# Last weighed sums of a softmax attention copied out of PSUM by VectorE instead of ScalarE

## What was changed

In both attentions the copies of groups 6 and 7 (two halves each, 4 of 16 copies) are made by VectorE. `arrange` books them on VectorE's clock, at 540 instead of 480 ns, and leaves them out of ScalarE's order; the order of TensorE's work behind them follows from that. VectorE's part at the end becomes: division of the first batch, copies of group 6, division of groups 4 to 6, then for each half of group 7 its copy and its division.

```diff
+COPIED_LATE = GROUPS - 2
...
             ready, g, half = waiting_copy.pop(0)
-            act = max(act, ready, turn_at.get((g - 1, half), 0.0)) + 480
-            copied[g, half] = act + ACT_TAIL + TO_PE
-            act_order.append(("copy", g, half))
-            waiting_turn.append((act + ACT_TAIL + TO_PE, g, half))
+            if g >= COPIED_LATE:
+                assert not todo_max and not todo_rows
+                dve = max(dve, ready, turn_at.get((g - 1, half), 0.0)) + 540
+                copied[g, half] = dve + DVE_TAIL + TO_PE
+            else:
+                act = max(act, ready, turn_at.get((g - 1, half), 0.0)) + 480
+                copied[g, half] = act + ACT_TAIL + TO_PE
+                act_order.append(("copy", g, half))
+            waiting_turn.append((copied[g, half], g, half))
...
-            for item in SIDE_ORDER:
-                side(item)
-            for n, (g0, g1, t0, t1) in enumerate(SHARES):
+            def copy_sums(g, half):
+                dve.wait_ge(weighed.sem, weighed.at(units_through(g, half)))
+                dve.wait_ge(scores_ready.sem, scores_ready.at(bank_of["turn", g - 1, half] + 1))
+                dve.tensor_copy(sums[:, half, :], sums_ps[:, :]).then_inc(sums_copied.sem, 1)
+
+            def divide(n):
+                g0, g1, t0, t1 = SHARES[n]
...
+            for item in SIDE_ORDER:
+                side(item)
+            divide(0)
+            for g in range(COPIED_LATE, GROUPS - 1):
+                for half in range(HALVES):
+                    copy_sums(g, half)
+            divide(1)
+            for half in range(HALVES):
+                copy_sums(GROUPS - 1, half)
+                divide(2 + half)
```

## The computation

```python
att = jnp.einsum('bhqd,bhkd->bhqk', q, k) * (1.0 / math.sqrt(D))
att = jnp.where(causal, att + slopes * rel, -jnp.inf)      # seventh block
att = jax.nn.softmax(att, axis=-1)
y = jnp.einsum('bhqk,bhkd->bhqd', att, v)
return y.transpose(0, 2, 1, 3).reshape(B, T, C) @ w_proj.T
```

## Baseline

| | us |
|---|---|
| median of 3 runs (lowest to highest) | 1111.75 (1110.2 to 1115.16) |
| the profiled execution, its own time | 1110.01 |
| span in its profile | 1108.3 |
| busy in it: TensorE, VectorE, ScalarE | 938.2, 693.5, 593.0 |

### One profiled run, no edit

One profiled execution on the slowest core, in us unless ns is written; L12 is line 12 of the kernel. 1 busy time (PEld: TensorE's weight loads), 2 busy tenths in 40 slices (PEclk: granted clock), 3 DMA queues, 4 the chain that ended last, 5 costly groups with the idle time before them and its releaser, 6 DMA issues. The chain is left out here.

```text
span 1108.3 us, 18081 instructions
## 1 busy us (share of the span) xinstructions
PE 938.2 (85%) x6684; PEld 475.6 (43%) x6684; DVE 693.5 (63%) x1503; ACT 593.0 (54%) x1129; POOL 170.5 (15%) x364
## 2 busy tenths in 40 slices
PE   3416999999986999889999769975799999996898
PEld 2212333333234777456777344542333333224554
DVE  4969899998035555667564563345889999304332
ACT  1221678778944675224676423333458877882332
POOL 0130212222112111211000100003122222221000
PEclk9655799999998999999999879977599999987899
DMA  3023111100004000000000000016111110001000
GB/s 99 30 89 82 31 37 54 30 3 3 1 1 162 1 1 1 1 1 1 1 1 1 1 34 1 0 36 192 38 33 30 32 31 3 1 1 35 1 18 20
DMA packets 22427, 31.56 MB, mean 28 GB/s; under 512 B 5808, under 2 KB 14384, under 8 KB 22064
## 3 DMA queue, kind: packets, MB, share of 16 engines
q1 hardware_dynamic: 22344, 30.46, 9.4%
HBM read 22.71 MB, written 7.34 MB: 27 GB/s over the span
## 5 line engine op out<-in xcount | busy, mean ns | idle before, releaser
L1170 ACT ACTIVATE probs<-score_ps 128x512 f32<-128x512 f32 (+2 forms) x640 | 310.4, 571 | 75.6 <-PE score_ps L1058 73.2
L1121 DVE TENSOR_REDUCE negmax<-side_ps 128x2 f32<-128x1024 f32 (+3 forms) x256 | 285.6, 1169 | 24.5 <-PE side_ps L1023 23.5
L1058 PE MATMUL score_ps<-q_stack,k_stack 54*128 54x512 bf16 (+3 forms) x768 | 169.2, 348 | 7.4 <-ACT probs L1170 3.6
L1081 PE MATMUL sums_ps<-probs,v_tok 128*9 128x512 f32 (+3 forms) x1536 | 163.7, 505 | 2.3 <-ACT sums L1160 2.2
L1023 PE MATMUL side_ps<-k_stack,q_stack 54*128 54x512 bf16 (+3 forms) x768 | 142.0, 370 | 9.7 <-DVE negmax L1121 8.5
L1208 POOL TENSOR_SCALAR_AFFINE_SELECT probs<-probs 128x512 f32<-128x512 f32 (+1 forms) x120 | 78.8, 673 | 287.5 <-ACT probs L1170 280.5
L2202 DVE SCALAR_TENSOR_TENSOR x<-banks,share,x 128x128 f32<-128x128 f32 x256 | 71.8, 343 | 78.7 <-PE banks L2145 77.8
L2145 PEld LDWEIGHTS banks<-w_moe,square 128*128 128x128 f32 x768 | 100.4, 191 | 47.7 <-issue 44.0
L2145 PE MATMUL banks<-w_moe,square 128*128 128x128 f32 x768 | 101.7, 275 | 2.0 <-DVE x L2202 1.1
L2130 PE MATMUL banks<-xT,w_moe 128*128 128x512 f32 x192 | 99.2, 600 | 0.0
L1058 PEld LDWEIGHTS score_ps<-q_stack,k_stack 54*128 54x128 bf16 x768 | 55.1, 96 | 97.7 <-ACT probs L1170 76.4
(11 more groups left out here) (222 smaller groups left out, 1202.9 us busy)
## 6 DMA issues: line engine op xcount, KB each, us to landing
parts_rot<-parts SPq DMA_DIRECT2D x4, 768.0 KB, 3.7
parts_ali<-parts SPq DMA_DIRECT2D x4, 768.0 KB, 4.1
w_pair<-w_pair SPq DMA_DIRECT2D x1, 2561.0 KB, 12.0
w_lora<-w_lora SPq DMA_DIRECT2D x2, 906.0 KB, 4.5
w_moe<-w_moe SPq DMA_DIRECT2D x1, 1540.0 KB, 6.3
q_stack<-parts_rot SPq DMA_DIRECT2D x16, 96.0 KB
k_stack<-parts_rot SPq DMA_DIRECT2D x16, 96.0 KB
q_stack<-parts_ali SPq DMA_DIRECT2D x16, 96.0 KB
```

The source lines that it names most:

```text
L1058: last = pe.matmul(score_slot(m)[:, at:at + b - a], k_stack[own(s), first + kt * P:first + (kt + 1) * P], q_stack[own(s), first + a:first ...
L1081: last = pe.matmul(sums_ps[j * SLOT:j * SLOT + DH + 1, a - half * CW:b - half * CW], v_tok[:, g * GROUP + j, kt, :], probs[:, (g * N + i) ...
L1121: last = dve.tensor_reduce(negmax[:, :, pair, first:first + step * (len(segments) - 1) + 1:step], bank[:, :, 0:len(segments) * n_keys * P] ...
L1170: act.activation(probs[:, u % PROBS_RING, j, 0:w], score_slot(m)[:, 0:w], ACT.Exp).then_inc(exp_done.sem, 1)
```

## Timing with the edit

The edit hardly moved the run time (-0.44%).

| | median us (lowest to highest), executions | mean granted clock |
|---|---|---|
| before, measured beside it | 1113.33 (1110.04 to 1117.18), 10 | |
| changed | 1107.10 (1103.95 to 1114.48), 10 | 0.904 |
| ratio | 0.9956, 95% interval 0.9940 to 0.9972 | |

By the ratio, to which the interval belongs, the change saves 4.9 us (0.44% of 1113.3; 3.1 to 6.7 by the interval); the two medians lie 6.2 us apart. The profiled execution of the changed kernel was its longest of ten (1114.48 us, clock 0.895).

The account below looks back on a forecast made before the run. The prediction took ScalarE, busy mostly with exponentials, to bound the last two groups of each attention. Three copies of 0.59 us per attention, 3.6 us in both, counted at three quarters, gave 2.7 us off: 1109.0 us, range 1105.0 to 1112.5.

Parts of the forecast that it names:

- the sum: Last two groups of each attention: at most 3 x 0.59 = 1.8 us each, 3.6 us in both, three quarters counted, 2.7 us.
- ScalarE as the limit: Last two groups of each attention: ScalarE, busy 8.1 to 9.4 of 10 us, is the fullest engine that can't overlap its work.
- The term that was called "a little": TensorE's transposes waited 8.2 us for 13 of 32 copies; a copy not queued behind an exponential could return a little.
- The last copy: Alone at each attention's very end, it stays on the path; VectorE's takes 0.55 to 0.69 us, adding nothing or 0.1 us.
- The order of work as the way to a loss: TensorE's new order fits worse, or TensorE is the limit: nothing saved, slower copies, about 1114 us; chance of slower 0.04.
- the granted clock only where it fell to 0.77: One window of the second attention: TensorE's clock falls to 0.77, making TensorE the closer rival to ScalarE there.

## Afterwards

### Why the prediction held, and where its reason was wrong

**The time.** It forecast 1109.0 us (range 1105.0 to 1112.5), 2.7 us less, with little chance of more than 0.5% either way; measured were 1107.1 us and a ratio of 0.9956 (0.9940 to 0.9972), 4.9 us less. Direction and range held; the gain was larger than forecast, and its interval reaches past 0.5%. That it came out so near is partly luck: the sum rested on another mechanism than the main one, and about half of the measured gain goes with the granted clock, which the sum did not hold.

**The main cause.** Within the attentions, a late copy now starts when its weighed sums are done, instead of in its place behind exponentials on ScalarE, and the next half's sums, which need the same PSUM bank, come sooner. At group 6's first half the copy began 0.96 us after the last weighed matmul before and 0.06 us after it with VectorE; a stretch of the first attention with three such copies fell from 29.58 to 27.43 us at full clock. With VectorE making the copies in the old order of work it was 27.36 us; when VectorE's copies then had to wait for the exponentials that used to stand ahead of them, it was 30.05 us, and the whole kernel was back at a ratio of 0.9999 (0.9976 to 1.0023), even with a mean clock of 0.9032 against 0.8997 for the kernel before beside it. This is the part of the gain that edits show; about half of the 4.9 us goes with the granted clock. The Trainium skill, page "PSUM — Partial Sum Buffer", section "Engine vs sequencer instructions", says that the queues of ScalarE and VectorE are strictly first in, first out. The trace agrees: before, ScalarE ran five exponentials (287.20 to 289.76 us) while the finished sums waited until 289.60 us.

**The step that failed: ScalarE as the limit.** The sum was three copies of 0.59 us per attention, three quarters of them counted, because ScalarE was the fullest engine (9.0 and 9.4 of 10 us) and was said to be unable to overlap its own work. Here the busy shares did not name the limit: the chain from the weighed sums through the copy to the next weighed sums did. Putting the same load back on ScalarE, as copies that nobody waits for, cost 0.80 us of the 2.15 us in the stretch, and no more up to the attention's last copy, against the 1.3 us per attention that the sum counted. ScalarE does overlap a little: behind a copy of 0.63 us its next exponential began after 0.47 us. With VectorE's copies held back as in the old queue, the load cost nothing up to the end of group 6's copies (20.25 us with and without it). So freed time counts only after the queueing is gone, and then for less than was summed.

**The term that was called "a little".** The prediction let a copy that no longer queues give back a little, on the 8.2 us for which transposes had waited. The loss was not in those waits, which even rose to 9.6 us, but in the copy's own late start. The table of waits shows little of it (weighed sums waited 2.2 us for 11 copies), since ScalarE was busy and TensorE had other work meanwhile. Queueing and freed time together were 2.15 us in that stretch, where the sum had 3 x 0.59 x 0.75 = 1.3 us per attention. It is not all kept: from the copy of group 7's first half to the last copy the second attention took 8.53 us instead of 7.84 us, both at full clock. Where those 0.69 us come from is not shown. If the first attention lost as much, some 1.5 us per attention remain, an estimate from these two differences.

**The last copy.** It was said to take 0.55 to 0.69 us and to add at most 0.1 us at the end. It takes 0.692 us instead of 0.592 us: right, at the upper end; no run shows the 0.55 us at the lower one.

**The order of work as the way to a loss.** The prediction's way to a loss was an order of TensorE's work that fits worse. With the new order but the copies left on ScalarE the kernel took 1120.3 us, 0.6% more than before, in part at a lower clock (0.8948; 2.7 us more at an equal one). At group 6's first copy TensorE then stood still for 1.07 us at the early transposes, against 0.23 us in the changed kernel. With VectorE's copies the order brought nothing in the stretch (27.36 us without it, 27.43 us with it) and 0.6 us up to the last copy (36.42 and 35.81 us). So the danger was real, and it is the early start on VectorE that keeps it away.

**What the clock adds.** The prediction named the granted clock only where it fell to 0.77 in one window of the second attention. In a second set of executions the changed kernel's mean clock was 0.9034 against 0.9004, and across executions 0.001 goes with 0.76 us, so some 2.3 us of the gain go with the clock and about 2 us remain at an equal one. That is a relation between executions, not shown by an edit. Swapping the engine alone left the clock at 0.9002 and the gain at 1.8 us (0.9984, 0.9968 to 1.0000). Why the changed kernel is granted more clock stays open. In one pair of traces the two attentions shortened by 3.1 and 2.2 us, but 1.0 and 2.2 us of that lie in pieces where only the kernel before had low clock. Of the other side, 4.1 us were given back in the unchanged stages between the attentions. These stages are longer in every trace whose copies start at once (645.5 to 646.0 us, against 641.9 to 643.6 us in the others), and there the clock right behind the first attention is lower (0.83) than before (1.00). The prediction had no such term, and the reason is open.

### What to carry to other kernels

A copy that frees the only buffer of a loop can be worth moving to an engine that starts it at once, even if that engine needs longer for it (0.69 us instead of 0.59 us here): look for the time between the producer's end and the copy's start, of which a table of waits shows little when the copying engine is busy. An order of work planned for such a prompt copy was a loss where the copy then queued after all. Where whole times move by 0.5% with the granted clock, read an edit in a stretch that has full clock in every trace, and follow the stretch to the end of the stage, since part of a gain can be lost behind it.

### What the runs showed of the hardware

VectorE's copy of 128x512 f32 out of PSUM took 690 to 693 ns in all runs, as long as its addition of that shape from PSUM (0.69 us), while ScalarE's took 579 to 649 ns. ScalarE's next exponential began 0.47 us after the start of such a copy (289.60 to 290.07 us), so moving it frees less than its duration (an inference from these two starts). The Trainium skill, page "ScalarE: Activation LUTs", section "What ACT_TABLE_LOAD costs", states that back-to-back activations overlap by about 93 ns; here the copy of 0.63 us and its successor overlapped by 0.16 us, which is more.

One program's executions spread over 8.6 us (before: 1109.0 to 1117.6 us) as the mean granted clock went from 0.906 to 0.893. Stretches of low clock lay in other stages in the changed kernel's traces than before; in one of them, whose code is unchanged, the same 32 matmuls took 6.96 us at a clock of 0.50 instead of 4.48 us at 0.80.
